# A head's projection matmuls in one run instead of three, in a fused attention and feed-forward kernel

## The edit

All eight projection matmuls of a head are issued behind its first shifted scores and ahead of its first scores. Within the second shifted scores, the tile of 128 columns is issued ahead of the one of 384 columns, each into the same place in the bank as before. The weighing stays where it was.

```diff
@@ shifted_scores(h, k)
                 need(pe, exp_done, u - 1)
-                at = 0
-                for t in T_TILES[k]:
+                for t in T_TILES[k][::-1]:
                     n = S - t * P
+                    at = S - P if t == 3 else 0
                     last = pe.matmul(bank[3 + u % 2][:, at:at + n], k_st[0:K_EXP, s, h % 4, t * P:(t + 1) * P],
                                      q_st[0:K_EXP, s, h % 4, t * P:S], start=True, stop=True)
-                    at += n
                 last.then_inc(t_done, 1)
@@ the loop over heads
                     for k in range(3):
                         shifted_scores(h, k)
+                        if i > 0 and k == 0:
+                            between(c, 8 * (i - 1), 8 * i)
                         scores(h + AHEAD, k)
-                        if i > 0:
-                            between(c, 8 * (i - 1) + 3 * k, 8 * (i - 1) + min(3 * k + 3, 8))
                         if i == 0 and c > 0:
                             if k == 1:
                                 weigh_values(c - 1, (0,))
```

## The program it belongs to

```python
x = x + attention(layernorm(x))      # q, k, v = split(h @ w_attn + b_attn)
#   scores = q @ k.T / 16 + slope[h] * (kpos - qpos), causal; softmax; @ v; @ w_proj + b_proj
x = x + ffn(layernorm(x))            # (silu(h @ w_gate.T) * (h @ w_up.T)) @ w_down.T
```

## Baseline

| | us |
|---|---|
| Time, median of 3 runs (931.21 to 940.0) | 932.85 |
| The profiled execution: time | 933.77 |
| its span in the profile | 932.1 |
| TensorE matmuls busy (93%) | 862.6 |
| TensorE weight loads busy, beside matmuls (62%) | 581.1 |
| VectorE busy (51%) | 477.0 |
| ScalarE busy (39%) | 366.0 |
| GpSimd busy (20%) | 182.1 |

### Its profile

How to read it: one execution, slowest core, us unless ns; L and a number is a source line. 1 busy time by engine, 2 the same in 40 slices (tenths; PEclk the granted TensorE clock), 3 DMA queues, 4 the chain that set the end, 5 groups by cost and what they waited for, 6 DMA issues and landing times. The chain is left out here.

```text
span 932.1 us, 13759 instructions
## 1 busy us (share of the span) xinstructions
PE 862.6 (93%) x5088; PEld 581.1 (62%) x5088; DVE 477.0 (51%) x931; ACT 366.0 (39%) x693; POOL 182.1 (20%) x337
## 2 busy tenths in 40 slices
PE   1999799989999999999998759999999999999998
PEld 1755355546554555555543348887888788878886
DVE  6487676666776676766765154453222312231223
ACT  4335466555555554655545423331111111121111
POOL 4123233232342333413332400000000000000000
PEclk9999999999999999999999979999999999999999
DMA  8764455545563545635543346202100210012001
GB/s 265 194 207 137 129 174 165 162 123 177 166 217 108 170 148 186 221 112 177 157 153 101 106 146 236 101 1 77 60 1 1 70 65 0 0 59 76 0 0 45
DMA packets 70562, 109.33 MB, mean 117 GB/s; under 512 B 13395, under 2 KB 38662, under 8 KB 70505
## 3 DMA queue, kind: packets, MB, share of 16 engines
q1 hardware_dynamic: 68457, 108.32, 36.7%
q10 hardware_dynamic: 2048, 0.27, 0.2%
HBM read 65.97 MB, written 42.32 MB: 116 GB/s over the span
## 5 line engine op out<-in xcount | busy, mean ns | idle before, releaser
L811 DVE TENSOR_REDUCE bm<-bank 128x3 f32<-128x384 f32 (+1 forms) x384 | 222.0, 595 | 101.1 <-PE bank L1013 98.4
L673 ACT ACTIVATE pt<-bank 128x512 f32<-128x512 f32 (+1 forms) x384 | 196.5, 527 | 163.0 <-PE bank L1035 157.1
L1011 PE MATMUL bank<-k_st,q_st 97*128 97x512 bf16 (+3 forms) x512 | 141.8, 303 | 12.7 <-DVE bm L811 11.6
L1035 PE MATMUL bank<-q_st,k_st 116*128 116x512 bf16 (+3 forms) x512 | 136.9, 308 | 16.7 <-DMA q_st<-mt 8.1
L1115 PE MATMUL bank<-fT_hi,wgu_hi 128*128 128x512 f32 x352 | 138.6, 394 | 5.5 <-DVE wgu_lo L1276 3.5
L1304 DVE TENSOR_TENSOR gu<-bank,silu 128x512 f32<-128x512 f32 x44 | 30.5, 692 | 219.5 <-issue 130.1
L1115 PE MATMUL bank<-fT_lo,wgu_hi 128*128 128x512 f32 x352 | 138.1, 392 | 0.0
L1115 PE MATMUL bank<-fT_hi,wgu_lo 128*128 128x512 f32 x352 | 137.7, 391 | 0.0
L1035 PEld LDWEIGHTS bank<-q_st,k_st 116*128 116x128 bf16 x512 | 41.4, 98 | 130.9 <-ACT pt L673 69.3
L1013 PE MATMUL bank<-mask_qk,identb 128*128 128x128 bf16 x512 | 106.6, 220 | 0.0
L583 POOL TENSOR_SCALAR_AFFINE_SELECT pt<-pt 128x256 f32<-128x256 f32 x128 | 52.1, 407 | 202.3 <-ACT pt L673 202.2
(11 more groups left out here) (95 smaller groups left out, 1223.4 us busy)
## 6 DMA issues: line engine op xcount, KB each, us to landing
stack_dram<-part SPq DMA_DIRECT2D x32, 384.0 KB, 2.6
q_st<-stack_dram SPq DMA_DIRECT2D x32, 384.0 KB
k_st<-stack_dram SPq DMA_DIRECT2D x32, 384.0 KB
stack_dram<-part SPq DMA_DIRECT2D x32, 256.0 KB, 3.1
pv_dram<-weighed SPq DMA_DIRECT2D x32, 256.0 KB, 4.1
weighed<-pv_dram SPq DMA_DIRECT2D x17, 256.0 KB
xt<-x SPq DMA_DIRECT2D x16, 256.0 KB, 4.2
stack_dram<-part SPq DMA_DIRECT2D x32, 128.0 KB, 3.4
```

Source lines behind the costliest of these rows:

```text
L673: act.activation(pt[:, h % PT_RING, COL0[k]:COL0[k] + WIDE[k]], bank[3 + (3 * h + k) % 2][:, 0:WIDE[k]], ACT.Exp, scale=1.0 / HD).then_inc ...
L811: dve.tensor_reduce(bm[:, h % 4, BM_AT[k]:BM_AT[k] + BM_N[k]], bank[k][:, 0:BM_N[k] * P].rearrange("p (n q) -> p n q", q=P), AX.X, ALU.max ...
L1011: pe.matmul(bank[k][:, at:at + n], q_st[0:K_MAX, s, h % 4, t * P:(t + 1) * P], k_st[0:K_MAX, s, h % 4, 0:n], start=True, stop=False)
L1035: last = pe.matmul(bank[3 + u % 2][:, at:at + n], k_st[0:K_EXP, s, h % 4, t * P:(t + 1) * P], q_st[0:K_EXP, s, h % 4, t * P:S], start=True ...
```

## Timing with the edit

Change in run time: +3.2%.

The changed kernel took 965.74 us, median of 10 runs, and the kernel before, in ten runs of its own, 936.83 us: a ratio of 1.0316, with a 95% interval of 1.0278 to 1.0355. That is 3.2% slower, where 0.4% was forecast, and outside the range.

What follows compares the result with a forecast made beforehand. The prediction took TensorE's matmuls to set the length of the attention heads. From 933 us it took off 15 for projection starts and added 17 for border waits and 2 for the maxima's DMA: 937 us, range 921 to 951.

Steps and rivals of the forecast that it cites:

- TensorE has the next matmul waiting nearly always: Attention part: TensorE rarely idles, so a head's length is close to the sum of its matmuls.
- The saving of 0.18 us a head: Three projection starts a head no longer follow a mask matmul, 0.06 us each; over 84 heads 15 us saved.
- The wait at the border behind a run, 0.26 us: Next head's first shifted scores wait for the second exponential's bank: 0.16 us plus about 0.1; 17 us added over 28 chunks.
- the five projection matmuls said to stand in the 1.03 us of the exponential: Before the change, five projection matmuls filled the 1.03 us from second shifted scores' start to their exponential's end.
- the 924 us of the other side: Strongest opposite case: border wait shrinks to 0.1 us, all 15 us saved, about 924 us; chance of over 1% faster 0.23.
- The VectorE reductions get a long run to catch up in, and cost nothing: VectorE's reductions of the scores catch up during the run of projection matmuls; no time added.
- The DMA of the row maxima, 2 us: The next chunk's maxima leave about 0.6 us later in their head, and their DMA already delayed TensorE; 2 us added.

## Looking back

### Why the prediction was wrong

**The main cause.** The loss of 3.2% (ratio 1.0316; medians 965.74 us against 936.83) comes from the run of eight projection matmuls in head 3, the last head of a chunk, and about half of it hangs on one thing: that the first scores of head 3 are issued behind this run. VectorE reduces these scores and only then takes the remainder of the query tile; ScalarE casts that remainder and only then takes the second exponential; and the next chunk's first shifted scores need that exponential's bank. In head 3 of chunk 21 the second exponential started 2.68 us into the head before the change and 4.45 us into it after. With the run of eight kept and the first scores of head 3 alone put ahead of it, the ratio to the kernel before fell from 1.0316 to 1.0135 (1.0091 to 1.0179). With the run in head 3 alone it was 1.0364, with the run in heads 1 and 2 alone 1.0069.

**"TensorE has the next matmul waiting nearly always."** This held for most heads of the kernel before, and is why the order looked free. It did not quite hold where it mattered: head 3 with a query tile took 3.89 us (median) where the same matmuls took 3.40 in head 2, so its border already waited. VectorE and ScalarE worked just behind TensorE: the cast of the query part began about 0.8 us after the remainder had, and the exponential right behind it.

**The saving of 0.18 us a head: right.** A projection matmul behind 512 columns costs 0.23 us, as in the middle of a run: from the shifted scores' start at 402.09 us to the third projection's at 402.78 there are 0.69 us for three matmuls. Head 1 went from 3.65 to 3.44 us (medians). The Trainium skill, in "TensorE: Matmul & The Clock Gate", step-by-step in Part 2, says that the weights of the next tile are loaded while this tile's matmul runs. The trace agrees, as far as the matmul is long enough: a 0.19 us weight load of a projection was covered by 512 columns and not by a mask's 128.

**The wait at the border behind a run, 0.26 us: about right where nothing else stands there.** Head 2 went from 3.40 to 3.43 us, so the 0.2 us saved was given back; head 3 with a value tile, which has no remainder and no cast, from 3.40 to 3.50. With these alone the time would, by the same sum, have stayed near the kernel before. Two slips in the working did not move the forecast: of the five projection matmuls said to stand in the 1.03 us of the exponential, three start within it (337.71, 338.03, 338.26), and the 924 us of the other side counts a wait of 0.1 us at two borders and no DMA, where three borders and the 2 us give 928.

**"The VectorE reductions get a long run to catch up in, and cost nothing": this step failed.** It counted VectorE's work (there was time for it) and not its order. The query tile is complete in head 2, and in chunk 21 ScalarE had taken its first part by 404.01 us, but VectorE's program reads it behind the reduction of the first scores, which the run delayed by eight matmuls, 1.8 us. The term was set to zero. All heads 3 together became 22.3 us longer, the DMA's part among them, and putting only their first scores back in front took 0.018 off the ratio, about 17 us. The page "TensorE: Matmul & The Clock Gate" of the Trainium skill says, in its section on the array's architecture, that ScalarE and VectorE are strict first-in, first-out. The trace agrees: ScalarE was idle for 1.52 us ahead of the cast at 406.01 us, with the shifted scores of the exponential behind it begun at 404.43.

**The DMA of the row maxima, 2 us: the mechanism was right, the size too small.** The next chunk's first shifted scores wait for it. This wait at chunk borders went from 6.3 to 13.7 us in the traces. Where the run was put into heads 1 and 2 alone, it still rose to 10.9 us, and all heads 3 became 8.4 us longer, which used up what heads 1 and 2 had gained (6.6 us) and a little more. The DMA does leave 0.6 us later, as forecast, but two things were left out. In chunk 21 it also took longer to land, 5.73 us for 4.37; why is open. And ScalarE reads the query tile's first part behind the issue of this DMA: that read began 1.25 us into head 3 (median of the twelve chunks with a query tile) instead of 0.71, and the second exponential 3.27 us into it instead of 2.78, though head 3 was spread as before. Part of the DMA's wait lies hidden under the chain: with the first scores of head 3 back in front, the DMA held the border of chunk 21 from about 400.3 to 401.97 us.

**The clock was not in the sum.** Head 0 became 7.5 us longer in all, though the change does no more in it than turn round two tiles of the shifted scores; with the same turn and the run in heads 1 and 2 alone, it was 0.5 us. Head 0 took over 5 us, instead of 4, three times before and eight times after; the clock was at its lower level for a part of it in one of the three and in seven of the eight. Two stretches of the changed kernel, head 3 of chunk 21 with its wait, then head 0 of chunk 22 (us; busy time by engine; granted clock, DMA share, GB/s):

```profile
402.10:407.80 5.70, 3.33 (x20) 2.31 (x20) 4.57 (x9) 3.18 (x7) 1.86 (x3) 0.99 0.64 197
407.80:413.40 5.60, 5.56 (x46) 2.11 (x46) 3.75 (x11) 2.26 (x5) 3.58 (x8) 0.71 0.81 249
```

After 2.41 us without a matmul the granted clock was 0.71 in the next head: part of it ran at 1.2 instead of 2.4 GHz, and the head took 5.5 us. The page "TensorE: Matmul & The Clock Gate" of the Trainium skill says, in Part 1, that the clock follows how busy the engine has been of late; here the drop follows the wait, which agrees. From the start of the first head to that of the last the clock was at 1.2 GHz for 13.7 us before and for 34.1 us after. As work takes at most twice as long there, half of the difference is an estimate of the most that the clock can have cost: about 10 us.

**Why mending a link did not help.** With the cast moved behind the second exponential, the wait for that exponential at the borders fell from 13.7 to 1.5 us, and the ratio stayed at 1.0306 (1.0259 to 1.0352). The cast was as late as before, and now held up the third exponential and, over GpSimd's third part, the masking that the weighing needs; the wait for the DMA stayed at 13.9 us. With the maxima's DMA issued earlier as well, head 3 with a query tile was down to 3.52 us, but head 0 and head 2 took more than was won, 973.36 us: in head 2 ScalarE's second exponential had come to stand behind a DMA issue that waits for VectorE. Moving the DMA alone left head 3 with a query tile at 5.20 us, so the DMA was not the first thing that held it.

What stays open. With the first scores of head 3 in front 1.35% was left, and the waits for the exponential at the chunk borders were still 8.9 us. The second exponential of head 3 with a query tile started 3.69 us into the head there, against 2.78 before, in most chunks behind the late read of the query tile's first part (1.65 us into the head instead of 0.71, medians). How this, the DMA and the clock share the 1.35% was not measured. Nor was the turned order of the two tiles timed by itself, as every variant kept it; with the run in heads 1 and 2 alone, order included, the loss was 0.7%.

### What to carry to other kernels

Before work of a full engine is regrouped, follow every result that moves later to the engines that read it, and then on through whatever stands behind those readers in program order, to the next wait of the full engine; an engine that is half idle can still be on time by only a few tenths of a microsecond, or be late already at the one place that counts. Put results that other engines wait for ahead of a long run, and work that nobody waits for behind them. Mend such a chain at its first late link: edits further down moved the loss and did not remove it.

### What was not expected of the hardware

A DMA issue on ScalarE's queue kept ScalarE from later work: two issues of 4 KB lasted 1.15 us (402.06), and the activation behind them started at 403.32 with 1.01 us of idle time put down to issue. From the first of these issues at 396.33 us to the matmul that the landing released at 401.97 us there were 5.6 us (first scores of head 3 put in front), while the median time to landing of these DMAs was 1.8 us before the change and 2.1 after, and the longest 4.7 and 6.2: sizing that term by the median would have missed it. And the issue passes its own lateness on: with the run in heads 1 and 2 alone it left 0.6 us later, and the read of the query tile behind it on ScalarE began 1.25 us into head 3 (median) instead of 0.71.
